# Copies from DRAM to DRAM in 8192-byte rows instead of one long run

**Profiler page.** The page is one execution under the profiler, slowest core; times in us unless marked ns, Lnnn a source line. Parts: engine busy times, 40 slices in busy tenths (PEclk is TensorE's granted clock), DMA queues, the critical chain, the costliest instruction groups (busy, mean ns, idle before and its releaser), DMA issues. The chain is left out here.

```text
span 259.0 us, 2465 instructions
## 1 busy us (share of the span) xinstructions
PE 156.0 (60%) x780; PEld 102.6 (40%) x780; DVE 145.1 (56%) x339; ACT 147.7 (57%) x195; POOL 80.5 (31%) x94
## 2 busy tenths in 40 slices
PE   0011314617727885988689698778968305657760
PEld 0010112515623735465364575437547104434430
DVE  3974889798499268867967874750480300030320
ACT  2871999987674797968967796622270003341310
POOL 0041463934710741481194119312000100050101
PEclk9999999999999657577875575757595755997998
DMA  7999999999989989999999999999999999769303
GB/s 259 424 434 425 425 425 407 413 412 437 435 350 473 442 383 456 420 406 439 409 452 378 431 416 351 369 345 356 371 344 349 353 366 375 313 218 424 138 40 162
DMA packets 7933, 95.98 MB, mean 371 GB/s; under 512 B 1137, under 2 KB 1137, under 8 KB 2161
## 3 DMA queue, kind: packets, MB, share of 16 engines
q1 hardware_dynamic: 5328, 76.96, 74.3%
q0 software_dynamic: 2592, 18.88, 18.7%
HBM read 86.39 MB, written 47.19 MB: 516 GB/s over the span
## 5 line engine op out<-in xcount | busy, mean ns | idle before, releaser
L318 ACT ACTIVATE junk<-x,neg_first 128x1536 uint8<-128x1536 f32 x48 | 75.1, 1565 | 19.1 <-DVE neg_first L409 8.8
L398 DVE TENSOR_REDUCE pooled<-x 128x96 f32<-128x1536 f32 x34 | 58.2, 1739 | 13.1 <-DMA x<-in_x 12.8
L492 DVE SCALAR_TENSOR_TENSOR sel<-pairs,coef,sel 128x1024 f32<-128x1024 f32 x18 | 22.7, 1281 | 60.5 <-PE pairs L648 60.4
L342 ACT ACTIVATE sel_t<-pairs,shift,rstd 128x1024 f32<-128x1024 f32 (+7 forms) x32 | 24.4, 828 | 40.0 <-PE pairs L617 40.0
L286 POOL TENSOR_TENSOR sum<-x 128x768 f32<-128x768 f32 x14 | 25.3, 1808 | 34.3 <-issue 23.2
L617 PE MATMUL pairs<-small,sel 128*128 128x128 f32 x144 | 27.0, 355 | 14.5 <-DMA sel<-in_patches,index 13.7
L617 PEld LDWEIGHTS pairs<-small,sel 128*128 128x128 f32 x144 | 23.5, 192 | 24.8 <-DMA sel<-in_patches,index 15.3
L451 DVE SCALAR_TENSOR_TENSOR beaten<-score,small,order 128x576 uint8<-128x576 f32 (+1 forms) x40 | 31.7, 813 | 0.3
L627 PE MATMUL hid<-sel_t,small 128*64 128x256 f32 x144 | 26.3, 531 | 6.6 <-ACT sel_t L342 6.6
L648 PE MATMUL pairs<-w,h 64*128 64x512 f32 x72 | 28.3, 877 | 0.0
L255 POOL DMA_INDIRECT sel<-in_patches,index x9 | 9.1, 1009 | 55.6 <-DMA out_x<-sel,index 44.4
(11 more groups left out here) (68 smaller groups left out, 183.8 us busy)
## 6 DMA issues: line engine op xcount, KB each, us to landing
out_x<-in_patches SPq DMA_DIRECT2D x24, 1536.0 KB, 62.4
x<-in_x SPq DMA_DIRECT2D x21, 1536.0 KB, 41.3
x<-in_x SPq DMA_DIRECT2D x6, 768.0 KB, 8.0
sel<-in_wide SPq DMA_DIRECT2D x1, 768.0 KB, 13.7
small<-in_small SPq DMA_DIRECT2D x1, 656.0 KB, 12.3
sel<-in_patches,index POOLq DMA_INDIRECT x9, 13.7
out_x<-sel,index POOLq DMA_INDIRECT x9, 10.2
```

Of the source, the lines that this page charges most:

```text
L318: nc.scalar.activation(junk[:, p % 2, :], X[n % SLOTS][:, p * PC_PIX:(p + 1) * PC_PIX], ACT.Square, bias=neg_first[:, n % 2:n % 2 + 1], ac ...
L342: done = nc.scalar.activation(sel_t[:, :, :, j, part].rearrange("c r i s -> c i r s"), pairs[:, j, :, :].rearrange("c i (r s) -> c i r s", ...
L398: nc.vector.tensor_reduce(pooled[:, n % 2, p * PC_P:(p + 1) * PC_P].rearrange("c (g w) -> c g w", w=GH), X[n % SLOTS][:, p * PC_PIX:(p + 1 ...
L492: nc.vector.scalar_tensor_tensor(out=v, in0=pairs[:, j], scalar=coef[:, m:m + 1], in1=v, op0=ALU.mult, op1=ALU.add).then_inc(refined, 1)
```

**Old kernel.**

| what | value |
|---|---|
| time, median of 3 runs | 261.69 us (261.33 to 261.98) |
| the profiled execution: own time, span | 260.78 us, 259.0 us |
| PE, DVE, ACT, POOL busy | 60%, 56%, 57%, 31% |
| moved by DMA | 95.98 MB, mean 371 GB/s |
| 24 copies DRAM to DRAM, issued from 10.1 to 131.8 us | 1536 KB each, median 62.4 us from issue to landing |
| DMA rate in 60 to 100 us, 180 to 216 us | 409, 358 GB/s |
| DMA rate in 227 to 243 us, 243 to 259 us | 265, 131 GB/s |

**Task.**

```python
pooled = x_pad.reshape(b, c, gh, p, gw, p).mean(axis=(3, 5))
r1 = jax.nn.silu(bn(conv2d(pooled, rw1), rg1, rb1))
scores = jax.nn.sigmoid(conv2d(r1, rw2) + rbias2[None, :, None, None]).reshape(b, num_patches)
top_vals, top_idx = jax.lax.top_k(scores, k)          # k = 144 of 576
sel = jnp.take_along_axis(patches, top_idx[:, :, None, None, None], axis=1)
y = pixel_unshuffle(sel.reshape(b * k, c, p, p), 2)
y = jax.nn.silu(bn(conv2d(y, ew1), eg1, eb1))
y = jax.nn.silu(bn(conv2d(y, dww, groups=HIDDEN, pad=1), dwg, dwb))
y = bn(conv2d(y, ew2), eg2, eb2)
refined = pixel_shuffle(y, 2).reshape(b, k, c, p, p) * top_vals[:, :, None, None, None]
...
x = x + _L0_conv_ref(_gn(x), ...)                     # _L0_conv_ref scatters refined to its patches
```

**Modification.** Both sides of each copy are described as 96 pairs of rows, the two rows of a pair 96 rows (half a chunk) apart, instead of as 192 rows that lie one behind another. The same 192 rows go to the same places, under the same semaphore, at the same place in the order.

```diff
 def copy_chunk(n, q):
     r = slice(n * NP + q * CH_ROWS, n * NP + (q + 1) * CH_ROWS)
-    sp.dma_start(out[r, :], patches[r, :]).then_inc(copied[n][q], 16)
+    sp.dma_start(out[r, :].rearrange("(b a) w -> a b w", b=2),
+                 patches[r, :].rearrange("(b a) w -> a b w", b=2)).then_inc(copied[n][q], 16)
```

**Forecast.** The prediction took the DMA engines to bound the kernel until about 220 us; 241 us of full work, some 3 of start and some 5 for last scatters gave a 249 us span, plus 2.7 predicted 251.5 us, range 245 to 261.

**After the run.** Faster: a run takes 4.9% less time than it did.

The changed kernel takes 248.85 us (median of 8 runs, 248.23 to 249.51) against 261.66 us for the kernel before in the same session (8 runs, 260.36 to 262.19): a ratio of 0.951 with a 95% interval of 0.9489 to 0.9532. The profiled execution took 248.94 us, with a span of 247.1 us against 259.0 before.

A forecast was written before the change was run, and what follows sets the result against it.

The forecast's parts named there:

- That an engine alternates between its queues piece by piece: DMA queues: with pieces cut from 49152 to 8192 bytes, a gathered row waits behind one sixth as much copy.
- The estimate of 8 to 12 us for a gather: Gathers of 8192-byte rows between 155 and 227 us: median landing time falls from 24.2 us to 8 to 12 us.
- That the cost per byte would not move: DMA queues: cost per byte hardly moves, as copies ran at 361 GB/s and 8192-byte rows at 362 GB/s.
- the one that put the tail's delay on the last gather: Tail: faster scatters free the buffer the last gather awaited 24.07 us, so it leaves some 20 us before 226.90.
- The forecast of the end of the tile chain, 236 us: Tail: with the last gather some 20 us earlier, the tile chain would be done near 236 us.
- That the bytes would set the end: End of kernel: 241 us of full DMA work forbids ending with the tile chain near 236 us.
- The allowance of 8 us: Span beside 241 us of full work: some 3 us of start and some 5 us for the last scatters.
- the forecast span of 249: Whole kernel: full work, start and last scatters give a span of 249 us, 10 less than 259.
- the 2.7 us added for time over span: Whole kernel: measured time lies 2.7 us above the span, added to the forecast span.
- The strongest counter-case: Copies between DRAM places: smaller pieces cost 10% more per byte, adding 10 us, delaying image loads, giving 265 us; slower 0.17.

**Why the prediction was right, and which step of it failed.**

Main cause: gathers that landed late behind long pieces of copy. In the kernel before, the gather of tile 6, issued at 179.24 us amid copies in 49152-byte pieces, took 36.8 us to land, and TensorE stood still for 13.06 us waiting for it. The gather of tile 7 took 26.7 us and landed at 228.6, just when TensorE was done with tile 6, and the last one landed at 233.4. With 8192-byte pieces they took 11.9, 11.2 and 14.9 us, the three tiles followed tile 5 with no wait for a gather, and the last tile was refined 17.05 us sooner. Of that the span got 11.9 us (259.0 to 247.1), as the last scatters then waited for copies. With the new form on the last fourteen copies alone the kernel took 248.36 us, and on the first ten alone 258.55 us, against 259.45 before on that chip. No run made one of the three gathers prompt by itself.

- **That an engine alternates between its queues piece by piece**, so that a gathered row waits behind one sixth as much copy, was right in direction and for long pieces, not in its size. From 160 to 200 us in the kernel before, the copies' queue moved 11.95 MB, or 243 pieces of 49152 bytes, and the other 2.27 MB, or 277 rows: 1.1 rows a piece. With 24576-byte pieces it was 461 pieces and 441 rows, again about one to one. But from 180 to 190 us, with a gather and a scatter under way all the while, the copies moved 3.00 MB beside 0.62 MB of rows with 49152-byte pieces, 2.92 beside 1.07 with 24576, 2.30 beside 1.14 with 8192 and 2.04 beside 1.30 with 4096. That is 4.8, 2.7, 2.0 and 1.6 bytes of copy for each byte of row, where one to one would give 6, 3, 1 and 0.5. The gather of tile 6 went 36.8, 20.1, 11.9 and 11.8 us with them. So small pieces do not alternate with the rows one to one, the copy beside a row fell to less than half and not to one sixth, and what held the gathers' queue back there was not tried. With the same 8192-byte rows in another order the gather took 11.6 us and the kernel 248.17 us, so it is not the half-chunk stride. The Trainium skill, in "DMA: Bandwidth & Descriptors", section "Queues, rings and completion order", says that each DMA engine goes round its queues and drains a whole packet, typically 9 to 17 descriptors, before it switches. The round agrees with the counts for long pieces.
- **The estimate of 8 to 12 us for a gather** was just met: 12.2 us in the median, 11.9 for that of tile 6. As the one sixth behind it did not come, this is in part luck.
- **That the cost per byte would not move** was right: 241.6 us of full DMA work before, 241.4 after. It is not so for any size: with 4096-byte pieces it was 244.8 us, and the kernel took 252.03 us, against 239.1 and 248.17 us with 8192-byte rows on the same chip.
- **The step that failed is the one that put the tail's delay on the last gather**: that the gather which waited 24.07 us for its buffer would leave 20 us sooner, and the tiles be done sooner for it. It does leave 29 us sooner, but the path ran through the two gathers ahead of it. In the kernel before it landed 7.9 us before TensorE came to its tile. With long copies kept and spare buffers for the last two gathers, the last one left at 198.62 instead of 226.90 us and the kernel took 259.46 us against 259.45, as the gather of tile 6 still took 36.6 us and that of tile 7 30.9. The wait would matter all the same once the two ahead are prompt, by an estimate from the two traces that no run tested: a last gather landing at 233.4, as before, is 9 us behind the moment at which TensorE now takes up its tile, 224.27. The forecast of the end of the tile chain, 236 us, came out at 236.08 by luck, as the late gathers ahead had held the tiles back by a similar amount.
- **That the bytes would set the end** was right. After the change the next-to-last scatter waited 13.40 us for copies, to 238.91 us, although its tile was refined by 225.3. The last tile was done at 236.08 and its scatter issued at 240.18: 17.05 us won by the tiles, less 3.8 us that this scatter issued later behind its tile, less 1.3 us that it ended later after issue, is 11.9 us.
- **The allowance of 8 us** beside the full DMA work (3 at the start, 5 for the last scatters) was too much: 5.7 us were idle. That is the 2 us by which the forecast span of 249 exceeded 247.1, and most of the difference between 251.5 and 248.85 us. The rest is the 2.7 us added for time over span: it set the median of several executions against the span of another one, whose own time was 260.78 us, 1.8 above its span, as after (248.94 and 247.1).
- **The strongest counter-case**, 10% more per byte and 265 us, did not come: not even half a row as piece cost as much, 3.4 to 5.7 us of DMA work where 10 were feared.

**What to carry to other kernels.**

Where bulk copies share the DMA engines with small transfers that an engine waits for, look at the piece size of the bulk copy beside that of the small one. Long pieces were no cheaper per byte here, and they trebled the latency of a gather (36.8 us against 11.9); pieces of the gather's own row size kept the price per byte, and half of it already raised it and took nothing more off the latency. To price such a wait, follow what each of the last tiles stood behind, one by one, and not the longest wait in the list. A wait of 24 us was worth nothing by itself, as two transfers ahead of it were late too, and a wait of 0.60 us hid a gather of 26.7 us that by itself, by the trace, would have kept the tail nearly where it was.

**What the hardware showed that was not expected.**

- A gather lands no sooner behind 4096-byte pieces (11.8 us) than behind 8192-byte ones (11.9 us), though halving from 49152 to 24576 took 16.7 us off. From 180 to 190 us the copies moved 1.6 bytes beside each byte of the other queue with 4096-byte pieces and 2.0 with 8192, where turns of one piece and one row would give 0.5 and 1. Why wasn't tried.
- SyncE spends much longer issuing when copies have more pieces. In the timeline of its queue after, the last fourteen copies take

```profile
111.31 81.59 SPq L219 DMA_DIRECT2D out_x<-in_patches  x14
```

against 33.45 us from 98.34 before; with 4096-byte pieces it is 94.34 us from 123.33. No cost of it shows here, as the DMA engines stay supplied: after, they are busy 90% or more in every slice of the page from 6 to 235 us.
- Moving 24 copies in 192 pieces each instead of 32 did not raise the total of DMA work (241.4 against 241.6 us), while with 384 pieces each it was 244.8 us, against 238.0 to 241.6 in all runs with longer pieces.
